# A mixture of experts with split weight rings, an earlier request for its second half's rows, and the next attention's opening steps behind its last tile

**Trace summary.** The page is one execution under the profiler, slowest core; times in us unless marked ns, Lnnn a source line. Parts: engine busy times, 40 slices in busy tenths (PEclk is TensorE's granted clock), DMA queues, the critical chain, the costliest instruction groups (busy, mean ns, idle before and its releaser), DMA issues.

```text
span 1215.0 us, 21036 instructions
## 1 busy us (share of the span) xinstructions
PE 942.0 (78%) x8055; PEld 541.2 (45%) x8055; DVE 781.9 (64%) x1986; ACT 583.9 (48%) x1083; POOL 275.3 (23%) x353
## 2 busy tenths in 40 slices
PE   5777689987758436677767899999568688679999
PEld 4233234435737413455542333566223233347767
DVE  6786888733103458887768972867787877664412
ACT  2456456663324407587644776323035456333342
POOL 2833300020211144786531000001120001000000
PEclk9789889988889856678786999999667989879999
DMA  8334230021665440176015104400102000100000
GB/s 310 100 77 93 52 111 3 5 86 36 171 181 147 125 119 1 53 195 122 11 45 178 61 3 69 77 1 18 35 27 99 35 1 2 36 0 1 3 7 10
DMA packets 49287, 82.11 MB, mean 68 GB/s; under 512 B 6563, under 2 KB 34676, under 8 KB 47684
## 3 DMA queue, kind: packets, MB, share of 16 engines
q1 hardware_dynamic: 46196, 76.16, 22.3%
q10 hardware_dynamic: 1968, 2.51, 0.8%
q0 software_dynamic: 1024, 2.10, 0.6%
HBM read 59.65 MB, written 21.63 MB: 67 GB/s over the span
## 4 chain that ended last, share of the span: by engine, by line
PE 48%; DVE 28%; issue 8%; ACT 5%; DMA 5%; POOL 4%; SPq 2%; ACTq 0%; POOLq 0%; DVEq 0%
DVE mx L2147 6%; PE ps_v L799 6%; PE ps_s L1010 5%; PE ps_e L1000 4%; PE ps_e L689 3%; PE ps_e L1185 2%; DVE mx L2139 2%; PE ps_s L1172 2%; PE ps_s L1065 2%; DVE ps_s L2121 2%; ACT work L1617 2%; PE ps_s L719 2%; DMA ffn_w<-in_L0f_tiles 2%; DVE xn L2091 2%; DVE stats L2073 1%
## 5 line engine op out<-in xcount | busy, mean ns | idle before, releaser
L1617 ACT ACTIVATE work<-ps_e 128x512 f32<-128x512 f32 x406 | 223.1, 597 | 114.5 <-PE ps_e L689 106.6
L2989 POOL TENSOR_TENSOR rstd<-rstd,halves 128x2 f32<-128x2 f32 x52 | 36.7, 705 | 588.3 <-DVE rstd L2078 588.0
L2147 DVE TENSOR_REDUCE mx<-ps_s 128x2 f32<-128x1024 f32 x128 | 153.6, 1221 | 21.8 <-PE ps_s L719 19.7
L799 PE MATMUL ps_v<-work,vaug 128*32 128x256 f32 x1536 | 129.8, 414 | 5.2 <-ACT work L1605 5.2
L689 PE MATMUL ps_e<-q_stack,ctx_stack 52*128 52x256 bf16 (+1 forms) x684 | 122.0, 293 | 9.6 <-ACT work L1617 3.6
L719 PE MATMUL ps_s<-ctx_stack,q_stack 49*128 49x512 bf16 (+1 forms) x296 | 91.2, 448 | 41.0 <-DVE mx L2147 31.1
L2121 DVE CUSTOM_DVE_ANT_0 ps_s<-ps_s,work 128x512 f32<-128x512 f32 x128 | 85.5, 713 | 9.2 <-PE ps_s L758 4.1
L689 PEld LDWEIGHTS ps_e<-q_stack,ctx_stack 52*128 52x128 bf16 (+1 forms) x684 | 43.6, 98 | 80.5 <-ACT work L1617 47.6
L1720 ACT ACTIVATE work<-ps_s,keep 128x512 f32<-128x512 f32 x64 | 43.6, 687 | 66.9 <-PE ps_s L1010 65.5
L1738 ACT ACTIVATE work<-ps_s,ffn_w 128x128 f32<-128x128 f32 x120 | 34.1, 370 | 73.0 <-PE ps_s L1065 73.0
L2352 DVE SCALAR_TENSOR_TENSOR x<-ps_e,gates,x 128x128 f32<-128x128 f32 x64 | 19.4, 346 | 59.5 <-PE ps_e L1000 56.6
(11 more groups left out here) (466 smaller groups left out, 2241.2 us busy)
## 6 DMA issues: line engine op xcount, KB each, us to landing
ffn_w<-in_L0f_tiles SPq DMA_DIRECT2D x30, 514.0 KB, 4.0
q_stack<-q_scr SPq DMA_DIRECT2D x32, 192.0 KB
ffn_w<-in_L1f_w SPq DMA_DIRECT2D x1, 3456.0 KB, 12.8
q_scr<-parts SPq DMA_DIRECT2D x16, 192.0 KB, 2.1
c_scr<-ffn_w SPq DMA_DIRECT2D x12, 256.0 KB
kx_scr<-ffn_w SPq DMA_DIRECT2D x12, 256.0 KB, 4.5
ctx_stack<-kx_scr SPq DMA_DIRECT2D x2, 1536.0 KB
ctx_stack<-c_scr SPq DMA_DIRECT2D x2, 1536.0 KB
```

Source lines behind the costliest of these rows:

```text
L799: m = pe.matmul(ps_v[j * COLS:(j + 1) * COLS, 0:S], values(b * nkt + k, g % 4 * GROUP + j), pt[:, j % 2, k % 2, :], start=(k == 0), stop=( ...
L1617: act.activation(pt[:, parity, :, :].rearrange("p k q -> p (k q)"), bank[exp_bank(use, h, parity)], ACT.Exp).then_inc(exped, 1)
L2147: m = dve.tensor_reduce(mx[:, b, :, pair, part], ps_s[i][:], AX, ALU.max, negate=True)
```

**Old kernel.**

| | before |
|---|---|
| median of three runs | 1219.24 us |
| profiled execution: time, span | 1216.35 us, 1215.0 us |
| granted TensorE clock, mean of the span | 0.869 |
| TensorE products busy | 942.0 us (78%) |
| VectorE busy | 781.9 us (64%) |
| ScalarE busy | 583.9 us (48%) |
| GpSimd busy | 275.3 us (23%) |
| tile weights, 30 transfers of 514.0 KB | 4.0 us median from issue to landing |

**Task.**

```python
x = x + L0_xattn(ctx, ctx, layernorm(x), ...)
x = x + L0_ffn(layernorm(x), ...)
x = x + L1_attn(layernorm(x), ...)

def L0_ffn(x, w_router, W1, b1, W2, b2, Ws1, bs1, Ws2, bs2):
    probs = softmax(einsum('btd,ed->bte', x, w_router))
    vals, idx = top_k(probs, 2)
    gates = sum(one_hot(idx, 8) * vals[..., None], axis=-2)
    acc = gelu(x @ Ws1.T + bs1) @ Ws2.T + bs2
    h = gelu(einsum('btd,efd->btef', x, W1) + b1)
    y = einsum('btef,edf->bted', h, W2) + b2
    return SCALE * (acc + einsum('bted,bte->btd', y, gates))

def L1_attn(x, W_qkv, b_qkv, ...):
    q, k, v = split_heads(x @ W_qkv + b_qkv)
    tq, sq = expmap0_split(q)      # sqrt, cosh, sinh of each head's norm
    tk, sk = expmap0_split(k)
    dist = arccosh(max(tq tk - sq sk, 1 + 1e-7))
    y = (softmax(causal(-dist ** 2 / sqrt(8))) * spike_mask) @ v
```

**Change tried.** The weights of a tile are split into two arrays, one with up weights and bias, one with down weights, each with a ring of four and semaphores of its own; an up place is free when the gelu that reads its bias is done. SyncE's order is written anew: up weights are asked for six tiles ahead, down weights four, each tile's owner is read beside its request, and the second half's rows are asked for behind the requests of loop step 10. The gates, the gated bias and the shared expert's down products of the first half move into slots 87, 93 and 94 of the cross-attention. The 36 opening steps of layer 1's attention all stand behind the last tile and take two score banks in turn instead of one. The first half's ranks go to bank `h0`, the gather is split by sample, and the combination of samples 2 and 3 stands among the opening steps.

```diff
-TILE_W = 2 * FH + FJ
+TILE_UP = FH + FJ
+GATES_AT = 87
+SHARED_AT = [93, 94]
-EARLY_A1 = 5
+EARLY_A1 = TILES
+SENT1 = 10
...
 # TensorE, l0_mixture
             for t in range(TAILX, LAST[X0]):
+                if t == GATES_AT:
+                    turn_gates("L0f", NE + 1, 0, ROUTE_AT["L0f"])
+                    gated_bias("L0f", 0, NE + 1, 0)
...
+                if t in SHARED_AT:
+                    shared_down(SHARED_AT.index(t))
                 cross_slot(X0, t, kp("L0x_fcT"), "L0f", window_tile)
             route("L0f", kp("L0f_router"), 1, (2, 3), "s1")
-            turn_gates("L0f", NE + 1, 0, ROUTE_AT["L0f"])
-            gated_bias("L0f", 0, NE + 1, 0)
-            shared_down(0)
-            shared_down(1)
             for q in range(BLOCKS0):
                 turn_sent(0, q)
...
                 if g == 0:
                     for j in range(FJ):
                         shared_up(1, j)
+                    shared_down(2)
+                    shared_down(3)
                     for q in range(BLOCKS0):
                         turn_sent(1, q)
-                    shared_down(2)
-                    shared_down(3)
-            for q in range(TILES - EARLY_A1, 36):
-                l1_early(q)
             del free["h0"], free["h1"]
             free["s0"] = (hidden, L0F_USES)
+            for q in range(TILES - EARLY_A1, 36):
+                l1_early(q, ring)
 # VectorE, l0_mixture
             for q in range(36):
-                l1_early(q)
+                l1_early(q, window_tile if q < TILES - EARLY_A1 else ring)
+                if q in (24, 31):
+                    b = 2 + (q == 31)
+                    combine(b)
+                    statistics(A1, b)
 # SyncE
+        def fetch_up(n):
+            g, i = divmod(n, TILES)
+            if i == 0:
+                sp.wait_ge(*after(destined, g + 1))
+            owner[n] = sp.value_load(expert_i[0:1, g, i:i + 1], min_val=0, max_val=NE - 1)
+            if n >= RING:
+                sp.wait_ge(hidden, UP_USE["tile", (n - RING) // TILES, (n - RING) % TILES] + 1)
...
+        def fetch_down(n):
+            if n >= RING:
+                sp.wait_ge(*after(tile_ps, n - RING + 1))
...
-        for g in range(2):
-            for i in range(RING if g == 0 else 0, TILES):
-                fetch_tile(g, i, owner[i])
-                if i >= 9 and i % 4 == 1:
-                    store_block(g, (i - 9) // 4)
-                if g == 1 and i == 2:
-                    store_block(0, 2)
-                if g == 1 and i == 3:
-                    store_block(0, 3)
-                    fetch_sent(1)
-            if g == 0:
-                owner = owners(1)
...
+        fetch_up(RING)
+        fetch_up(RING + 1)
+        for n in range(2 * TILES):
+            g, i = divmod(n, TILES)
+            if n + RING < 2 * TILES:
+                fetch_down(n + RING)
+            if n + RING + 2 < 2 * TILES:
+                fetch_up(n + RING + 2)
...
+            if n == SENT1:
+                fetch_sent(1)
+            if i % 4 == 3 or i == TILES - 1:
+                store_block(g, i // 4)
 # GpSimd, l1_attention
             split_keys(A1, 0, map_T, 2)
+            gather(2)
             split_keys(A1, 1, map_T, 4)
             split_queries(A1, 1, map_T, 3)
-            gather(1)
+            gather(3)
```

More of the change, by code:

```diff
@@ L376, in build @@
     at = 2 * FH
-    tile_ring = [ffn_w[:, at + i * TILE_W:at + (i + 1) * TILE_W] for i in range(RING)]
-    at += RING * TILE_W
+    up_ring = [ffn_w[:, at + i * TILE_UP:at + (i + 1) * TILE_UP] for i in range(RING)]
+    at += RING * TILE_UP
+    down_ring = [ffn_w[:, at + i * FH:at + (i + 1) * FH] for i in range(RING)]
+    at += RING * FH
     xg = ffn_w[:, at:at + TILES * E].rearrange("p (i f) -> p i f", i=TILES)
@@ L431, in build @@
         semaphore(n) for n in ("rms_var", "rope_ps", "roped", "v0_ps", "v0_done", "lam_sum", "consts"))
-    d_scattered, d_gathered = semaphore("dma_scattered"), semaphore("dma_gathered")
-    rope_k, mask_row, vx_set = semaphore("rope_k"), semaphore("mask_row"), semaphore("vx_set")
+    d_scattered, d_gathered = semaphore("dma_scattered"), [semaphore(f"dma_gathered{i}") for i in range(2)]
+    rope_k, vx_set = semaphore("rope_k"), semaphore("vx_set")
     ctx_ps, ctx_done, gram_ps, gram_done, ctx_bias, c_split, kx_split, far_done, farT_ps, farT_done = (
@@ L462, in build @@
     ranked, rank_ps, destined, tile_ps, evacuated, turned_x_ps, turned_x, combined = (
-        (roped, 2 * B), (rope_ps, 2 * B), (rms_var, B), (farT_ps, B), (farT_done, B), (v0_ps, B), (lam_sum, 1),
+        (roped, 2 * B), (rope_ps, 2 * B), (rms_var, B), (farT_ps, B), (farT_done, B), (v0_ps, B), (lam_sum, 2),
         (consts, 1))
-    tile_there = [(d_x, 16), (d_l0a, 16), (d_raw, 48), (d_cwrite, 192)]
+    up_there = [(d_x, 16), (d_l0a, 16), (d_raw, 48), (d_cwrite, 192)]
+    down_there = [(d_rows, 16), (d_bf, 128), (d_b2, 48), (d_mask3, 0)]
+    mask3_there = d_mask3, 16 * (2 * TILES // RING) + 16
+    mask_row = lam_sum, 1
     zeroed, x_there, x_scattered, y_stored, y_gathered = (
-        (d_lam, 16), (d_lam, 48), (d_scattered, 0), (d_keep, 16), (d_gathered, 0))
+        (d_lam, 16), (d_lam, 48), (d_scattered, 0), (d_keep, 16), [(d, 0) for d in d_gathered])
     UP0, HID0, DOWN0, BIAS0 = ({"L1f": L0F_USES, "L3f": 0}, {"L1f": L0F_USES, "L3f": 0},
@@ L551, in c_of @@
         return l1_c0 if u == 0 else l1_c[u % 2]
+    rank_bank = ["h0", "m"]
     L2_PROD, L2_OUT, L2_SCORE = [3072, 11264, 0, 1152], [3328, 3648, 768, 2176], [3584, 3904, 1024, 2432]
@@ L1014, in rank @@
         def rank(g):
-            claim("m")
+            name = rank_bank[g]
+            ps = bank[name]
+            claim(name)
             pe.wait_ge(*after(ranked, g + 1))
-            pe.matmul(ps_m[:, 0:32], before_b, chosen_b[:, 0:32], start=True, stop=False, skip_group_check=True)
+            pe.matmul(ps[:, 0:32], before_b, chosen_b[:, 0:32], start=True, stop=False, skip_group_check=True)
             for t in range(3):
-                pe.matmul(ps_m[:, (t + 1) * NE:4 * NE], all_b, chosen_b[:, 0:(3 - t) * NE], start=False, stop=t == 2,
+                pe.matmul(ps[:, (t + 1) * NE:4 * NE], all_b, chosen_b[:, 0:(3 - t) * NE], start=False, stop=t == 2,
                           skip_group_check=True)
             for t in range(4):
-                m = pe.matmul(ps_m[:, 4 * NE:5 * NE], all_b, chosen_b[:, t * NE:(t + 1) * NE], start=t == 0, stop=t == 3,
+                m = pe.matmul(ps[:, 4 * NE:5 * NE], all_b, chosen_b[:, t * NE:(t + 1) * NE], start=t == 0, stop=t == 3,
                               skip_group_check=True)
             m.then_inc(rank_ps[0], 1)
-            free["m"] = after(destined, g + 1)
+            free[name] = after(destined, g + 1)
         def turn_sent(g, q):
@@ L1058, in tile_up @@
             n, at = UP_USE["tile", g, i], g * TILES + i
-            name, w = f"h{n % 2}", tile_ring[at % RING]
+            name, w = f"h{n % 2}", up_ring[at % RING]
             claim(name)
-            pe.wait_ge(*after(tile_there[at % RING], 16 * (at // RING + 1)))
+            pe.wait_ge(*after(up_there[at % RING], 16 * (at // RING + 1)))
             if i % 4 == 0:
@@ L1071, in tile_down @@
             at = g * TILES + i
-            name, w, hid = f"e{i // 4 % 2}", tile_ring[at % RING], tile_hid[at % RING]
+            name, w, hid = f"e{i // 4 % 2}", down_ring[at % RING], tile_hid[at % RING]
             if i % 4 == 0:
                 claim(name)
+            pe.wait_ge(*after(down_there[at % RING], 16 * (at // RING + 1)))
             pe.wait_ge(hidden, UP_USE["tile", g, i] + 1)
             for j in range(FJ):
-                m = pe.matmul(bank[name][:, i % 4 * P:(i % 4 + 1) * P], hid[:, j, :], w[:, FH + j * E:FH + (j + 1) * E],
+                m = pe.matmul(bank[name][:, i % 4 * P:(i % 4 + 1) * P], hid[:, j, :], w[:, j * E:(j + 1) * E],
                               start=(j == 0), stop=(j == FJ - 1))
@@ L1086, in l0_mixture @@
                     pe.wait_ge(d_w, 16)
+                if t == GATES_AT:
+                    pe.wait_ge(d_b2, 48)
+                if t == GATES_AT:
+                    turn_gates("L0f", NE + 1, 0, ROUTE_AT["L0f"])
+                    gated_bias("L0f", 0, NE + 1, 0)
                 for j in range(done, done + SHARED_BEFORE.get(t, 0)):
@@ L1089, in l0_mixture @@
                 done += SHARED_BEFORE.get(t, 0)
+                if t in SHARED_AT:
+                    shared_down(SHARED_AT.index(t))
                 cross_slot(X0, t, kp("L0x_fcT"), "L0f", window_tile)
-            pe.wait_ge(d_b2, 48)
             claim("g0")
@@ L1113, in l0_mixture @@
                     if g == 1 and i >= EARLY_A1:
-                        l1_early(i - EARLY_A1)
+                        l1_early(i - EARLY_A1, window_tile)
                 if g == 0:
@@ L1314, in l1_roots, with l1_early @@
             free[f"s{i}"] = (clamped, 4 * u + j + 1)
-        def l1_early(q):
+        def l1_early(q, tile):
```

(102 more changed lines are left out.)

**Forecast.** The prediction took the mixture's tiles to wait for the latency of their weights more than for bandwidth or products. Its terms, -6 -19 -12 +20 = -17 us, gave 1202 us, with 1187 to 1216 us in 8 of 10.

**After the run.** New time over old: 0.9626, so faster.

The kernel takes 1174.84 us after the change (median of 10 runs, 1172.05 to 1182.37) against 1220.71 us before (10 runs, 1216.49 to 1226.07). The ratio is 0.9626 with a 95% interval of 0.9599 to 0.9652: 45.9 us less between the medians. The two profiled executions are only 38.65 us apart (1216.35 and 1177.70 us), since the one of before lies at the short end of its runs and the one of after in the upper half of its own. The near pairs are the first score products of layer 1's attention.

The account below looks back on a forecast made before the run.

Parts of the forecast that it names:

- Work moved ahead of the routing: Ahead of the first tile: the shared expert's down products and the gates leave for the cross-attention's last slots, -6 us.
- The gap between the halves: From the first half's last product to the second half's first tile: 30 us shrink to some 11, -19 us.
- The tiles: In both halves: up places free after the gelu, six ahead, give 35 us a half instead of 38 and 44.5, -12 us.
- The hyperbolic steps behind the last tile: Between second projection and first near-pair product: the chain, about 34 us, now lies wholly behind the last tile, +20 us.

**Why the time fell by 45.9 us where 17 were forecast.**

**The main cause is the tiles' weights.** In the kernel before, a tile's weights came in one transfer into one of four places, a place was freed by its tile's down product, and the products of a tile began only when all of it had landed. With both rules put back in the changed kernel (an up place freed late and asked for four tiles ahead; a tile waiting for both halves of its weights) the halves took 45.1 and 44.5 us, where the change has 30.6 for each, and the kernel 1200.9 us instead of 1174.8. That is about 28 us by the ratios (0.9856 against 0.9626). About half of it is each rule: freeing late and asking four tiles ahead costs 14.6 us (38 us a half), waiting for the whole tile 13.4 us more. The reason is a short turn: between a down product and the tile that needs the place, other tiles give TensorE only two groups of products of some 0.9 us each, while a transfer took 4.0 us from issue to landing. In the kernel before, the first tile's down products (303.64) ended at 304.70 us, SyncE asked for the next weights of that place at 304.88, TensorE ran out of products at 306.5, and the tile began at 308.58:

```profile
303.64 1.06 PE L1077 MATMUL ps_e<-ffn_w,work 128*128 128x128 f32 x8
...
304.54 1.06 PE L1065 MATMUL ps_s<-ffn_w 128*128 128x128 f32 x8
...
304.88 7.09 SPq L3286 DMA_DIRECT2D ffn_w<-in_L0f_tiles  x3
...
305.43 1.06 PE L1077 MATMUL ps_e<-ffn_w,work 128*128 128x128 f32 x8
...
308.58 1.17 PE L1065 MATMUL ps_s<-ffn_w 128*128 128x128 f32 x8 [2.09 <-issue]
...
309.55 1.92 PE L1077 MATMUL ps_e<-ffn_w,work 128*128 128x128 f32 x8
```

Behind the wait eight down products took 1.92 us instead of 1.06, at a granted clock of 0.50 (309.6 to 311.3 us), the lower level, against 1.00 from 301 to 306.5: part of what the waits cost came as a lower clock.

With places freed by the gelu and asked for six tiles ahead, and a tile's up products no longer waiting for its down weights, a half takes 30.6 us, and TensorE is busy in 29.4 and 28.4 of them.

Counted from the kernel before, only the first half's 14.6 us of this are left in the total. The second half's 16.0 us paid for the opening steps that now stand behind it.

The forecast's four terms, one by one, in the two profiles; together they measured -38.3 us against -17:

- **Work moved ahead of the routing: forecast -6, measured -11.9 at the first tile.** The mechanism was right, but most of the gain is not from it. The prediction gave no price to the first half's ranks going to a bank of their own. With the ranks put back in the bank that the cross-attention's tail uses, the kernel took 9.6 us more and the first tile came at 296.7 instead of 288.5 us, 8.3 us later. What is left, some 3.6 us, is by difference the worth of the moved gates and shared products; that was not tried alone.
- **The gap between the halves: forecast -19, measured -11.7.** The step that failed was a misread row. The chain of waits leaves TensorE at 337.9 us for SyncE, and the prediction took that tile for the half's last. Four more down products follow, until 345.6; the gap was 22.3 us, not 30, and is 10.6 now. The level forecast for afterwards, some 11 us of turns and shared-expert products, came out, but the reason given (asked for behind tile 11, the transfer hides behind tiles) fell: with the request held back until the last tile was done, the gap was still 10.56 us, because the shared expert's products cover the transfer. What shortened it was in the main the order of SyncE's work. With the same late request and 15 reads of owners ahead of it, the gap was 17.7 us and the kernel took 7.9 us more. That accounts for 7.2 of the 11.7 us. The rest was not tried: before, the shared expert's down products stood behind the turns (3.6 us of the chain at 364.5 us) and now stand ahead of them, and the rows' transfer took 10.2 us, with the requests of four tiles just ahead of it, against 5.5 us behind the reads. The Trainium skill, "DMA: Bandwidth & Descriptors", section "Anatomy of one DMA — SWDGE (gpsimd) path", says that a semaphore wait happens on the issuing sequencer before dispatch, not in the DMA engines. The trace agrees: held back on SyncE by the semaphore of the last down product (318.9 us), the request was issued at 319.4. Reads in the same program order did the like: 8.8 us lay between the request before them and the one for the rows.
- **The tiles: forecast -12, measured -30.6 (14.6 and 16.0).** This is the step that missed most, by 18.6 of the 21 us between forecast and profiles. It had the mechanism and sized it at 35 us a half without a row for that, 6 us above the 28.9 us of products that it had read; the wait for weights all but went away (0.3 us of it is left in the two halves), and what is left is the products. Its start was wrong too: the first half took 45.2 us, not 38, and those 28.9 us covered 216 of its 263 products, at a clock of 0.91.
- **The hyperbolic steps behind the last tile: forecast +20, measured +15.9.** Right in kind, too dear by 4 us.

The last two terms hang together. From the second half's first tile to the first near product the kernel before took 61.0 us and the kernel after 61.0 us: what that half won, the later chain gave back. Putting the first ten steps between the tiles again left the time as it was (1177.1 us, ratio 0.9657 with 0.9592 to 0.9721; 61.9 us in that stretch): its second half lost 6.9 us to rows that were not normalised yet and 4.9 us to a gelu behind table loads. So where the steps stand gains nothing here, and what the profiles gained is what they had gained by the second half's first tile, 38.2 us: 11.9 ahead of the first tile, 14.6 in the first half, 11.7 in the gap.

The three undoings that cost time, the weights (28.1 us), the bank (9.6) and the reads (7.9), add up to 45.6 us. That this is near the whole of 45.9 is chance: each is uncertain by 6 to 9 us, by the intervals, and half of the first is the second half's share, which the opening steps used up. By the marks of the profiles 30.1 of the 38.3 us are traced to something undone (8.3 to the bank, 14.6 to the weights in the first half, 7.2 to the reads), and 8.2 are not.

The forecast had the right sign, but its range (1187 to 1216 us) was too narrow on the fast side by 12 us: it left 6 us a half of a wait that all but went away, and gave one moved bank no price.

**What to carry to other kernels.**

Before sizing a ring, compare the time between a place's release and the next need for it with the transfer's time from issue to landing. If the first is shorter, releasing each part at its own last reader can be worth more than fewer, larger transfers. In a chain of waits, a jump from one engine to another does not say that the first engine stopped there: look at its own timeline before taking a row for the end of a stage. And price every line of a diff: a buffer that changes its bank is easily passed over, and undoing that one line cost 9.6 us here, a fifth of the gain.

**What the runs showed of the hardware.**

Halving a transfer did not halve its time. 514 KB took 4.0 us from issue to landing (median) in the kernel before, where the DMA engines are busy 0.5 of the time in the tiles. In the two runs with places freed late (0.5 to 0.7) 258 KB took 2.9 and 3.0 us and 256 KB 3.1; in the kernel after (0.8) they took 3.8 and 4.0 us. From 4.0 us for 514 KB and some 3.0 for half of it, an estimate leaves 2 us of a transfer that do not grow with its size. The Trainium skill, "DMA: Bandwidth & Descriptors", section "Anatomy of one DMA — SWDGE (gpsimd) path", puts a fixed part of about 2.0 us on each transfer, for the path issued from GpSimd. These transfers are issued by SyncE, and the estimate lies near that figure.

With the ranks in the bank of the cross-attention's tail, a wait of 2.3 us for that bank came with a first tile 8.3 us later than after the change; 0.7 us of that lay ahead of the wait, and most of the rest behind it. After the wait the granted clock, a mean over its two levels of 1.2 and 2.4 GHz, was 0.76 in 250 to 255 us and 0.84 in 275 to 297 us, and in the kernel before, with the same wait, 0.65 and 0.80 up to its first tile. In the six profiles without the wait it was 1.00. Six of the shared expert's up products took 5.15 us on the chain instead of 2.79.
